# Decoder kernel: the last six value units between the first attention's first tiles and scores

### What is the reference?

```python
x = layernorm(x + L0_attn(x))
x = layernorm(x + L0_xattn(x, ctx, ctx))
x = layernorm(x + L0_ffn(x))
x = layernorm(x + L1_attn(x))        # 32 heads, 8 key/value groups, rotary positions, causal
x = layernorm(x + L1_xattn(x, ctx))  # 32 heads, 8 key/value groups, biases
x = layernorm(x + L1_ffn(x))
# L1_attn, per head: q, k = rope(x @ wq), rope(x @ wk); v = x @ wv
#   out = softmax(mask(q @ k.T / sqrt(128))) @ v;  result = concat(out) @ wo
```

### Which lines change?

Units 34 to 39 (`WOVEN` to `LATE` - 1) change their place in TensorE's order: one stands behind each of the five tiles, and the last one between the first and the second scores. They use the banks `pO` and `pY` instead of `pA`. Units 36 to 39 use the staging places 1 and 3 alone, and a rotation that writes over a staging place waits for the stores from that place, instead of all rotations waiting for all stores. The first values are loaded back once units 0 to 31 are stored. On ScalarE and GpSimd the splits of the four output chunks move from ahead of the first softmax (ScalarE) and from between the rotations (GpSimd) to behind the first and the second softmax.

```diff
--- before.py
+++ after.py
@@ -65,6 +65,7 @@
     + [("xval", q, b) for q in range(QUADS) for b in range(B)]\
     + [("key", g, half) for g in range(HB, GROUPS) for half in range(2)]
 X_UNITS, LATE = 3 * B, 5 * B
+WOVEN = LATE - 6
 LATE_STAGES = 3
 
 ATTN_STEPS = [([2, 3], []), ([4], []), ([], [(0, 0), (1, 0)]), ([], [(2, 0)]), ([], [(3, 0)]), ([], [(4, 0)]),
@@ -585,6 +586,8 @@
 
         def u_bank(u):
 
+            if WOVEN <= u < LATE:
+                return (pO, pY)[u % 2]
             return pY if u < 8 else pA[u % 2]
 
         def u_pe(pe, u):
@@ -630,9 +633,17 @@
             g, b = divmod(n, B)
             return [LATE + b - 2] if not G.cross and g == GROUPS - 1 and b >= 2 else []
 
+        def place_of(u):
+
+            return (1, 3)[u % 2] if u >= LATE - STAGES else u % STAGES
+
+        def kept_of(p, u):
+
+            return 16 * sum(place_of(v) == p for v in range(u))
+
         def stage(u):
             if u < LATE:
-                return stages[:, u % STAGES, :]
+                return stages[:, place_of(u), :]
             return (m1[:, 0, :], m1[:, 1, :], m2[:, 0, :])[(u - LATE) % LATE_STAGES]
 
         def u_act(act, u):
@@ -644,7 +655,7 @@
             elif u >= LATE:
                 act.wait_ge(attn.roped, len(attn.every))
             elif u >= STAGES:
-                act.wait_ge(u_kept[u % STAGES], 16 * (u // STAGES))
+                act.wait_ge(u_kept[place_of(u)], kept_of(place_of(u), u))
             if kind == "key":
                 c = (SLOT_XATTN + n) * 8 + K_TILE
                 act.activation(stage(u), u_bank(u), ACT.Identity, bias=tbias[:, c:c + 1]).then_inc(u_staged, 1)
@@ -659,12 +670,12 @@
                 dst = k_kept[n, :, part * HALF:(part + 1) * HALF]
             else:
                 dst = v_kept[n + (QUADS if kind == "xval" else 0), :, part, :]
-            kept = u_kept[u % STAGES] if u < LATE else u_late_kept[(u - LATE) % LATE_STAGES]
+            kept = u_kept[place_of(u)] if u < LATE else u_late_kept[(u - LATE) % LATE_STAGES]
             sp.dma_start(dst, stage(u)).then_inc(kept, 16)
 
-        def u_all_kept(eng):
-            for s in range(STAGES):
-                eng.wait_ge(u_kept[s], 16 * len(range(s, LATE, STAGES)))
+        def u_all_kept(eng, u=LATE):
+            for p in range(STAGES):
+                eng.wait_ge(u_kept[p], kept_of(p, u))
 
 
         class Grouped:
@@ -750,7 +761,7 @@
             if G.cross and j in (4, 5):
                 pe.wait_ge(u_staged, LATE + 3 + j)
             if not G.cross and j < 2:
-                pe.wait_ge(u_staged, LATE - 1 + j)
+                pe.wait_ge(u_staged, WOVEN - 1 + j)
             tile_product(pe, pA[j % 2], t, half, xTh, xTl).then_inc(G.tile_ready, 1)
 
         def pe_turn_p(pe, G, n):
@@ -785,6 +796,8 @@
             pe.wait_ge(G.t_hi, n + 1)
             if b % HB == 0:
                 pe.wait_ge(vt_lo[half], vals_of(G, g) + 1)
+            if n == 0 and not G.cross:
+                pe.wait_ge(u_staged, LATE)
             terms = [(Vh[:, b, :], Vl[:, b, :], PTh[:, :], PTl[:, :])]
             product_high_first(pe, pO, terms, "moving")
             pe.wait_ge(G.t_lo, n + 1)
@@ -830,11 +843,13 @@
             u_pe(pe, X_UNITS + 3)
             turn_pe(pe, G.k, 6)
             turn_pe(pe, G.k, 7)
-            for u in range(X_UNITS + 4, LATE):
+            for u in range(X_UNITS + 4, WOVEN):
                 u_pe(pe, u)
             for t in range(REP + 1):
                 pe_tile(pe, G, (0, t, 0))
+                u_pe(pe, WOVEN + t)
             pe_scores(pe, G, 0)
+            u_pe(pe, LATE - 1)
             pe_scores(pe, G, 1)
             for t in range(2):
                 pe_tile(pe, G, (0, t, 1))
@@ -963,7 +978,7 @@
                 return
             behind = {X_UNITS + 2 + c: ("val", 3, c) for c in range(NC)}
             behind.update({X_UNITS + 6 + t: tile_chunk(G, 0, t) for t in range(REP + 1)})
-            for u in range(X_UNITS, LATE):
+            for u in range(X_UNITS, LATE - 1):
                 u_act(act, u)
                 if u == X_UNITS + 1:
                     turn_act(act, G.k, 4)
@@ -974,11 +989,14 @@
                 if u in behind:
                     chunk = behind[u]
                     split_hi(act, chunk, (f_y, B) if chunk[0] == "val" else tile_free(G, chunk))
-            for k in range(NO):
-                split_grouped_hi(act, out_chunk(G, 0, k))
             act_split_loaded_v(act, G, 0, 0)
             act_exps(act, G, 0)
+            u_act(act, LATE - 1)
+            split_grouped_hi(act, out_chunk(G, 0, 0))
+            split_grouped_hi(act, out_chunk(G, 0, 1))
             act_exps(act, G, 1)
+            split_grouped_hi(act, out_chunk(G, 0, 2))
+            split_grouped_hi(act, out_chunk(G, 0, 3))
             split_grouped_hi(act, tile_chunk(G, 1, 0))
 
         def act_steps(act, G, nxt):
@@ -1130,6 +1148,9 @@
             g, t, half = tile
             r = G.place[tile]
             pool.wait_ge(G.rope_m, r + 1)
+            if g == 0 and t >= 3:
+                place = 2 * (t - 3) + half
+                pool.wait_ge(u_kept[place], kept_of(place, LATE))
             pool.tensor_tensor(tile_dst(G, t, half), m1[:, r % 2, :], m2[:, r % 2, :], ALU.add).then_inc(G.roped, 1)
 
         def pool_norm(pool, G, n):
@@ -1158,16 +1179,17 @@
                 split_lo(pool, ("val", 3, c))
             for t in range(REP + 1):
                 split_lo(pool, tile_chunk(G, 0, t))
-            u_all_kept(pool)
             for t in range(REP + 1):
                 pool_rope(pool, G, (0, t, 0))
-                if t < NO:
-                    split_lo(pool, out_chunk(G, 0, t))
             pool_split_loaded_v(pool, G, 0, 0)
             pool_norm(pool, G, 0)
+            split_lo(pool, out_chunk(G, 0, 0))
+            split_lo(pool, out_chunk(G, 0, 1))
             pool_rope(pool, G, (0, 0, 1))
             pool_norm(pool, G, 1)
             pool_rope(pool, G, (0, 1, 1))
+            split_lo(pool, out_chunk(G, 0, 2))
+            split_lo(pool, out_chunk(G, 0, 3))
             split_lo(pool, tile_chunk(G, 1, 0))
 
         def pool_steps(pool, G):
@@ -1295,10 +1317,11 @@
             for t in range(REP + 1):
                 keep([30 + t])
                 load_behind(tile_chunk(attn, 0, t))
+            u_all_kept(sp, X_UNITS + B)
+            sp_vals(sp, attn, 0, 0)
+            sp_vals(sp, attn, 0, 1)
             keep(range(35, LATE))
             u_all_kept(sp)
-            sp_vals(sp, attn, 0, 0)
-            sp_vals(sp, attn, 0, 1)
             for k in range(NO):
                 load_behind(out_chunk(attn, 0, k))
             load_behind(tile_chunk(attn, 1, 0))
```

### Where does the old version spend its time?

The page is one execution under the profiler, slowest core; times in us unless marked ns, Lnnn a source line. Parts: engine busy times, 40 slices in busy tenths (PEclk is TensorE's granted clock), DMA queues, the critical chain, the costliest instruction groups (busy, mean ns, idle before and its releaser), DMA issues.

```text
span 1349.4 us, 18478 instructions
## 1 busy us (share of the span) xinstructions
PE 1310.9 (97%) x6704; PEld 1096.7 (81%) x6704; DVE 748.7 (55%) x1422; ACT 594.6 (44%) x1744; POOL 557.4 (41%) x474
## 2 busy tenths in 40 slices
PE   7998999899999999999999999999999999999897
PEld 6877778788888888888888888888888888888676
DVE  4345240687777777777777544343434343434656
ACT  5445223244444444444444535545454545454510
POOL 4522323555555545555555443333333333333400
PEclk8999999999999999999999999999999999999999
DMA  6132124211111111111111321111112111111001
GB/s 224 55 111 85 48 78 164 63 48 47 40 48 41 54 40 47 40 47 40 48 39 46 113 69 48 47 56 47 56 47 66 53 55 48 55 48 55 16 1 63
DMA packets 56441, 80.81 MB, mean 60 GB/s; under 512 B 5024, under 2 KB 21664, under 8 KB 56352
## 3 DMA queue, kind: packets, MB, share of 16 engines
q1 hardware_dynamic: 56208, 79.38, 18.9%
q10 hardware_dynamic: 144, 0.26, 0.1%
HBM read 64.94 MB, written 14.68 MB: 59 GB/s over the span
## 4 chain that ended last, share of the span: by engine, by line
PE 93%; DVE 4%; ACT 2%; issue 1%; DMA 0%; POOL 0%; SPq 0%; DVEq 0%; ACTq 0%; POOLq 0%
PE ps L286 15%; PE ps L288 15%; PE ps L287 15%; PE ps L293 11%; PE ps L300 11%; PE ps L294 11%; PE ps L775 8%; PE ps L761 4%; PE ps L332 1%; DVE xTl L341 1%; PE ps L1337 1%; PE ps L1437 1%; DMA qT<-in_ctx 0%; ACT xTh L337 0%; DVE stats L368 0%
## 5 line engine op out<-in xcount | busy, mean ns | idle before, releaser
L286 PE MATMUL ps<-xTh,wtl 128*128 128x512 f32 (+2 forms) x616 | 252.3, 410 | 3.3 <-DVE xTl L341 3.3
L288 PE MATMUL ps<-xTh,wth 128*128 128x512 f32 (+2 forms) x616 | 241.6, 392 | 0.0
L287 PE MATMUL ps<-xTl,wth 128*128 128x512 f32 (+2 forms) x616 | 240.6, 391 | 0.0
L1049 DVE TENSOR_TENSOR x<-ps,x 128x512 f32<-128x512 f32 x128 | 88.4, 691 | 256.5 <-PE ps L300 256.5
L293 PE MATMUL ps<-wouth,OTh 128*128 128x512 f32 x528 | 206.6, 391 | 4.4 <-ACT OTh L909 2.3
L294 PE MATMUL ps<-woutl,OTh 128*128 128x512 f32 x528 | 206.0, 390 | 0.0
L1138 POOL TENSOR_TENSOR prob<-prob,rsum 128x512 f32<-128x512 f32 x128 | 133.2, 1041 | 157.1 <-DVE rsum L1067 157.1
L901 ACT ACTIVATE prob<-sm,nbias 128x128 f32<-128x128 f32 x256 | 99.8, 391 | 176.8 <-DVE nbias L1063 176.8
L276 POOL TENSOR_TENSOR woutl<-raw,wouth 128x512 fp32r<-128x512 f32 x88 | 113.1, 1287 | 108.6 <-ACT wouth L269 108.6
L901 ACT ACTIVATE prob<-ps,nbias 128x128 f32<-128x128 f32 x256 | 90.5, 366 | 137.6 <-DVE nbias L1063 137.6
L276 POOL TENSOR_TENSOR wtl<-raw,wth 128x512 fp32r<-128x512 f32 x87 | 111.7, 1284 | 94.6 <-ACT wth L269 94.6
(11 more groups left out here) (189 smaller groups left out, 2268.9 us busy)
## 6 DMA issues: line engine op xcount, KB each, us to landing
raw<-in_w_tile SPq DMA_DIRECT2D x91, 256.0 KB, 2.6
raw<-in_w_out SPq DMA_DIRECT2D x72, 256.0 KB, 2.6
v_kept<-qT SPq DMA_DIRECT2D x32, 256.0 KB, 2.1
VT<-v_kept SPq DMA_DIRECT2D x32, 256.0 KB, 3.6
raw<-in_w_val SPq DMA_DIRECT2D x16, 256.0 KB, 3.2
KT<-k_kept SPq DMA_DIRECT2D x16, 256.0 KB, 3.1
qT<-in_ctx SPq DMA_DIRECT2D x8, 256.0 KB, 6.1
x<-in_x SPq DMA_DIRECT2D x8, 256.0 KB, 6.1
```

What stands on the lines that cost most here:

```text
L286: pe.matmul(o, wl, xh, start=first, stop=False)
L287: pe.matmul(o, wh, xl, start=False, stop=False)
L288: return pe.matmul(o, wh, xh, start=False, stop=last)
L1049: dve.tensor_tensor(x[:, b, :], pY, x[:, b, :], ALU.add).then_inc(G.y_added, 1)
```

### How fast was the old version?

| what | value |
|---|---|
| time, median of 3 runs | 1349.31 us (1348.71 to 1349.84) |
| profiled execution, its own time | 1351.18 us |
| its span | 1349.4 us |
| TensorE busy | 1310.9 us, 97% of the span |
| VectorE / ScalarE / GpSimd busy | 748.7 / 594.6 / 557.4 us |
| chain that ended last | TensorE 93%, VectorE 4%, ScalarE 2%, issue 1% |

### What happened to the run time?

The edit hardly moved the run time (-0.43%).

The changed kernel takes 1343.97 us (median of six runs, 1343.22 to 1345.47), the kernel before 1349.29 us beside it (six runs, 1348.70 to 1349.84). The ratio is 0.9957, with a 95% interval of 0.9947 to 0.9967: 0.43% faster, which is 5.8 us of 1349.3 us (4.5 to 7.2 us). The medians differ by 5.3 us. Put on the 1349.31 us that the prediction started from, the ratio gives 1343.5 us.

The account below looks back on a forecast made before the run. TensorE, busy for 97% of the span, was taken to set the end. Filled gap 2.7 plus clock 1.7 gave 4.4 us, 1344.9 us; with a few tenths lost, 1345.1 us, range 1343.7 to 1347.6 us.

Parts of the forecast that it names:

- The filled gap: Between fifth tile and first scores on TensorE: one unit fills 2.72 of the 3.62 us gap, about 0.9 us stay.
- The clock: Behind the first scores' gap: the short remaining gap leaves the clock up, gaining 1.7 us; otherwise the time is 1346.6 us.
- The first softmax: Between first and second scores: the last unit hides it, first probabilities ready some 2.5 us before they are needed.
- A few tenths lost behind GpSimd's later splits: Behind the first normalisation: four chunk splits make 5.2 us of GpSimd backlog, so a few tenths may be lost.
- The place: The fifth tile's gap and the slow score products behind it: cost 3.62 + 1.71 = 5.3 us, gain 4.4 us.
- The strongest way to the other side: Second half's rotations: GpSimd backlog grows the 0.57 us gap past 3 us, slow clock costs 2 us, time near 1350 us.

### Why the prediction held in its mechanism and was too small in its size

The main cause of the measured outcome is one unit, 2.7 us of matmuls, that fills TensorE's wait between the fifth tile and the first scores, which need the fifth tile rotated by VectorE and GpSimd. With that unit alone put back ahead of the fifth tile the kernel took 1349.50 us, 0.9995 of before (0.9987 to 1.0004); with only the last two units moved, and none woven between the tiles, it took 1344.52 us, 0.9964 of before (0.9952 to 0.9976).

- **The filled gap: right.** The forecast was that 2.72 of the 3.62 us are filled and about 0.9 us stay. The wait fell from 3.62 to 0.91 us, 2.71 us.
- **The clock: right.** The forecast was 1.7 us more, since a gap of 0.9 us would leave the clock up. The granted clock behind the gap went from 0.55 to 1.00. With the unit put back it fell to 0.57 again. From a marker ahead of the change (the same weight split on GpSimd, 213 to 216 us into the kernel) to the scores of the fifth sequence, before and changed kernel differ by 4.34 us, of which 4.34 - 2.71 = 1.63 us are left for the clock. The forecast's 1.71 us set a length of the timeline (3.49 us for sixteen score products) against one of the chain (0.89 us for eight). In the timeline alone sixteen take 1.95 us at the full clock, when both units stand ahead of the scores, so that they account for 1.54 us of the loss.
- **The first softmax: right.** The probabilities were to be ready 2.5 us before they are needed, and were 2.45 us early. The prediction gives no working for its 2.5 us, so the close match proves little.
- **A few tenths lost behind GpSimd's later splits: wrong.** The prediction took 0.2 us off the gain for that backlog. The later wait of the fifth sequence's scores for a rotation was 0.57 us before and after, so nothing was lost there. One rotation, of the second half's keys, did come late on GpSimd: its inputs were ready at 257.60 us and it started at 258.06 us, behind two of the moved splits. TensorE did not wait for it.
- **The size: too small.** The forecast gain was 1349.3 - 1345.1 = 4.2 us. The ratio says 5.8 us (4.5 to 7.2 us), which is 1343.5 us on the forecast's 1349.3 us, 0.2 us below the range's lower end of 1343.7 us. Two terms of the sum failed. The smaller is the 0.2 us taken off for the backlog, measured at nothing. The larger is the rest of the kernel, which the sum put at nothing without a reason. The place itself gave 4.34 us of the 4.4 us forecast for it. Ahead of any changed instruction eight traces, four with the 3.62 us gap and four without it, reached the marker between 212.92 and 215.64 us, and in one execution of the kernel before a slow clock near the end cost another 2.1 us. In the mean of four the marker comes 1.4 us earlier where the gap is filled; 4.34 + 1.4 would make the measured ratio. But one trace of the changed kernel reached it as late as the kernel before did (214.43 us). Whether that mean is chance or an effect of the change is left open, and so is the cause of the 1.0 to 1.5 us by which the medians and the ratio exceed the place.
- **The strongest way to the other side** (a backlog that makes the later wait grow past 3 us and brings a slow clock of its own) did not come about. A small piece of it showed when both units stood ahead of the scores: the later wait grew from 0.57 to 1.32 us, and the clock stayed at 1.00.

On the price of the clock, the Trainium skill, "TensorE: Matmul & The Clock Gate", section "HAM oscillation — how this bites in real kernels", counts the loss as half of the time spent at the low level. These traces agree roughly: the granted clock was 0.55 over the 3.5 us behind the gap, most of them at the low one of its two levels (1.2 and 2.4 GHz), and the loss was 1.63 us, a little under half of 3.5 us.

### What carries over to other kernels?

Before weaving much work into a stage, find the one wait that TensorE really makes there and put one independent unit of about that length behind the product it waits for; here two moved units gained what six did, and putting back the one behind the fifth tile lost it all. Count the clock with the gap: a 3.62 us gap cost 3.62 + 1.63, or 5.3 us. Do not try to close the last microsecond before asking which engine sets the next stage: a second unit filled the last 0.91 us of the gap and gained only 0.42 us, because a wait some 25 us later grew from 0.57 to 1.32 us. And compare single traces from a marker on, not by their whole span: here what came ahead of all changed code varied by 2.7 us.

### What did the runs show of the hardware?

**Where the clock fell and where it did not.** In all four traces with the 3.62 us gap (three of the kernel before, one with the unit put back) the clock fell behind it (0.55, 0.56, 0.65 and 0.57 over 3.5 us); the gaps of 0.91, 0.57 and 1.32 us left it at 1.00. At the start of the kernel the level differs between executions of one kernel. Timeline of TensorE, eight products of 128 columns, in the second trace of the changed kernel, and then in its first:

```profile
13.65 2.05 PE L1360 MATMUL ps<-m,sm 128*128 128x128 f32 x8 [2.84 <-POOL m L1933]
18.05 1.91 PE L1360 MATMUL ps<-m,sm 128*128 128x128 f32 x8
```
```profile
13.51 1.13 PE L1360 MATMUL ps<-m,sm 128*128 128x128 f32 x8 [2.89 <-POOL m L1933]
16.61 1.89 PE L1360 MATMUL ps<-m,sm 128*128 128x128 f32 x8
```

The first eight products take 2.05 us in one and 1.13 us in the other, and the next eight begin 1.44 us later. That is nearly all of the 1.51 us by which the two traces differ at the marker. The Trainium skill, "TensorE: Matmul & The Clock Gate", section "Part 1: The HAM clock gate", says that the number of slow matmuls at a kernel's start varies from run to run; these traces agree.

A second place of this kind lies at 85 us. There TensorE waits 2.05 us for ScalarE in all eight traces, in code that the change does not touch. Timeline of TensorE in the third trace of the kernel before, and then in its first:

```profile
84.96 1.25 PE L1437 MATMUL ps<-qT,prob 128*128 128x136 f32 x8 [2.05 <-ACT prob L1662]
...
86.44 0.63 PE L287 MATMUL ps<-cTl,Vh 128*128 128x512 f32 x1
```
```profile
85.71 1.19 PE L1437 MATMUL ps<-qT,prob 128*128 128x136 f32 x8 [2.05 <-ACT prob L1662]
...
86.97 0.40 PE L287 MATMUL ps<-cTl,Vh 128*128 128x512 f32 x1
```

From 85 to 90 us the granted clock is 0.66 in one and 1.00 in the other. The same wait was followed by a slow stretch in three of the eight traces (the third of the kernel before, the one with the unit put back, and the one with both units ahead of the scores), and in these three the marker comes 1.6 us later, counted from this wait, than in the five others (130.2 to 130.3 us against 128.6 to 128.7 us). So here a 2.05 us wait cost its 2.05 us or 1.6 us more, by the execution, with the gap filled or not.

**VectorE waits for GpSimd on a tiny operation.** The timelines of VectorE and GpSimd in the kernel before, and then in the changed kernel:

```profile
259.81 0.17 DVE L1063 TENSOR_SCALAR nbias<-nmax 128x4 f32<-128x4 f32 x1
...
275.67 0.91 DVE L1063 TENSOR_SCALAR nbias<-nmax 128x4 f32<-128x4 f32 x1
276.49 0.68 DVE L1023 TENSOR_TENSOR m<-ps,cst 128x512 f32<-128x512 f32 x1
...
275.51 1.04 POOL L1138 TENSOR_TENSOR prob<-prob,rsum 128x512 f32<-128x512 f32 x1
```
```profile
269.88 0.91 DVE L1081 TENSOR_SCALAR nbias<-nmax 128x4 f32<-128x4 f32 x1
...
269.73 1.04 POOL L1159 TENSOR_TENSOR prob<-prob,rsum 128x512 f32<-128x512 f32 x1
```

The scaling of four maxima takes 0.17 us while GpSimd rests, and 0.91 us when GpSimd has just begun a normalisation: it ends at 276.58 us, 0.03 us after GpSimd does (276.55 us). In the changed kernel the ends are 270.79 and 270.77 us. The Trainium skill, "SBUF — State Buffer", section "Who interferes with whom", names a port pair that the two engines share and that, when VectorE runs in a two-port mode, the first to issue holds for its whole instruction. These ends fit that; in which mode this operation ran, no run here shows. The rotation that the fifth sequence's scores wait for begins on VectorE as this operation ends (the row at 276.49 us). So the 0.74 us of lengthening may well be behind the 0.57 us wait that is left; no run tried it.
